# A graph attention layer: one walk over the edges instead of two

### What does this kernel compute?

```python
q, k, v = (x @ W).reshape(n, 8, 16)      # for Wq, Wk, Wv
scores = einsum('ehd,ehd->eh', q[row], k[col]) / 4
smax = segment_max(scores, col)
exp = exp(scores - smax[col])
ssum = segment_sum(exp, col)
out = segment_sum(v[row] * (exp / (ssum[col] + 1e-8))[..., None], col)
attn = out.reshape(n, 128) @ Wo + bo
```

### What does the change do?

The maximum is taken only within a step (128 edges) and its value for each edge is found by short scans of 128 columns over a block of four or two groups. Values are weighed by `exp(score - maximum within the step)` in the gathering ring (now ten groups deep) and multiplied with a one-hot at once, into a PSUM bank; VectorE adds the 144 columns of a step (8 maxima, 8 sums, 128 features) to sums in SBUF. Nodes that lie wholly inside a step are done with that. The first and the last node of each step, which may go on in the neighbouring steps, are left out of the one-hot (`dloc_in`) and are summed by two extra small matmuls per step against mark columns (`ends`); their 880 rows are joined by scans after the walk and added in 32 merge steps. Tables for this are made during the sorting rounds before. The picks by TensorE, `v_park`, the node fetches and the second walk are gone. ScalarE makes all one-hots of the sums. The biases are added by VectorE in the first body.

```diff
+LATE_WEIGH, LATE_SUM, LATE_ADD = 5, 6, 7
+BLOCKS = [range(0, 4), range(4, 8), range(8, 10)]
+NBLK = len(BLOCKS) * BODIES
+SCAN_AT = {4: 0, 8: 1, 0: 2}
+BACK_AT = {5: 0, 9: 1, 3: 2}
+PEN_AT = {2: 0, 6: 1, 9: 2}
+SW = 2 * HEADS + D
+BS = 60
...
-        v_park = nc.dram_tensor("v_park", [NG * P, U * D], F32, kind="Internal").ap()
...
-            def park(k, j, first, last):
...
-                sp.wait_ge(sem(f"gathered{j % RING}"), attended(k, j))
-                sp.dma_start(v_park[bass.DynSlice((k * UNROLL + j) * P, P), :].rearrange("p (u f) -> p u f", u=U),
-                             ring[j % RING]).then_inc(sem(f"parked{j % RING}"), 16)
...
-                sp.dma_start(values[j], v_park[bass.DynSlice((k * UNROLL + j) * P, P), :].rearrange("p (u f) -> p u f", u=U)).then_inc(value_in(j), 16)
-            over_groups(sp, unpark)
...
+            def gather_both(k, j, first, last):
+                if j % RING == 0:
+                    hold(pool, sem("idx_staged"), 2 * k + j // RING + 1, "pool")
+                if not first:
+                    hold(pool, sem("a_summed"), (k - 1) * UNROLL + j + 1, "pool")
+                for u in range(U):
+                    i = j % RING * U + u
+                    pool.indirect_dma_start(of_group(j)[:, u, :], None, qv_rows[:, :],
+                                            bass.IndirectOffsetOnAxis(ap=idx_stage[:, j // RING, i:i + 1], axis=0)
+                                            ).then_inc(sem(f"landed{j}"), 16)
...
-            def by_node(dram, into, turned, store, picked):
-                hold(pool, turned, LB, "pool")
-                pool.dma_start(dram.rearrange("(p s) e -> p (s e)", p=P), by_slot).then_inc(store, 16)
-                hold(pool, store, 16, "pool")
-                for w in range(NW):
-                    pool.indirect_dma_start(into[:, w, :], None, dram[:, :],
-                                            bass.IndirectOffsetOnAxis(ap=slot_row[:, w:w + 1], axis=0)).then_inc(picked, 16)
...
-            by_node(max_rows, m_node3, sem("m_by_slot"), sem("m_stored"), sem("m_picked"))
-            by_node(den_rows, den3, sem("den_by_slot"), sem("den_stored"), sem("den_picked"))
...
+            over_bodies(pool, gather_both)
+            pool.wait_ge(sem("rel_ready"), 1)
+            pool.wait_ge(sem("a_summed"), NG - (UNROLL - 4))
+            for s in range(STEPS2):
+                pool.tensor_scalar(onehot2[:, s * P:(s + 1) * P], iota_node[:, :], rel[:, s:s + 1], None, ALU.is_equal).then_inc(sem("merge_onehot"), 1)
             pool.wait_ge(sem("x1T_mm"), NB)
...
+            def ends_of_steps(r):
+                if r == 1:
+                    v.wait_ge(sem("params_ready"), 6)
+                    step(v.tensor_scalar(firsts_t, dst16, 0.0, 1000.0, ALU.is_lt, ALU.mult))
+                    step(v.tensor_scalar(lasts_t, dst16, float(P), -1000.0, ALU.is_ge, ALU.mult))
...
+                if r == 3:
+                    settle()
+                    step(v.tensor_reduce(first_of, firsts_t, AX.X, ALU.min))
+                    step(v.tensor_reduce(last_of, lasts_t, AX.X, ALU.max))
+                    step(v.tensor_copy(ident16, ident[:, :]))
...
+                if r == 6:
+                    step(v.tensor_tensor(is_first, dst16, cols_over(first_alone), ALU.is_equal))
+                    step(v.tensor_tensor(is_last, dst16, cols_over(last_of), ALU.is_equal))
+                if r == 7:
+                    settle()
+                    step(v.tensor_tensor(at_first, is_first, breaks[:, :, 0:P], ALU.mult))
+                    step(v.tensor_tensor(at_last, is_last, breaks[:, :, 1:P + 1], ALU.mult))
+                    settle()
...
+            def add_biases(j):
+                ws = slice(5 * j % NW, 5 * j % NW + 5)
+                to, row = (h, 0) if j < 5 else (x, 5)
+                v.tensor_tensor(to[:, ws, :], to[:, ws, :], rows[:, row:row + 1, :].to_broadcast([P, 5, D]), ALU.add).then_inc(sem("biases_in"), 1)
...
+            def scan_block(c, n, part):
+                rows_ = len(BLOCKS[c]) * U * HEADS
+                if part == 0:
+                    v.wait_ge(sem("x_turned"), n + 1)
+                    v.wait_ge(sem("pen_here"), n + 1)
+                    v.tensor_tensor_scan(ps[0:rows_, PX + P:PX + 2 * P], pen_here[0:rows_, 0:P], ps[0:rows_, PX:PX + P],
+                                         NONE, ALU.add, ALU.max).then_inc(sem("a_scan"), 1)
+                if part == 1:
+                    hold(v, sem("a_scan"), 2 * n + 1, "v")
+                    if not (isinstance(n, int) and n == 0):
+                        v.wait_ge(sem("turned_back"), n)
+                    v.tensor_tensor_scan(m_local[0:rows_, ::-1], pen_here[0:rows_, 1:P + 1][:, ::-1], ps[0:rows_, PX + P:PX + 2 * P][:, ::-1],
+                                         NONE, ALU.add, ALU.max).then_inc(sem("a_scan"), 1)
+                if part == 2:
+                    hold(v, sem("a_scan"), 2 * n + 2, "v")
+                    v.tensor_tensor(p_local[0:rows_, :], ps[0:rows_, PX:PX + P], m_local[0:rows_, :], ALU.subtract).then_inc(sem("x_less"), 1)
+            def place_max(c, k, n):
+                v.wait_ge(sem("p_placed"), copies_before(k, c) + copies_of(c))
+                s0 = k * UNROLL * U + 16 * c
+                for to, i0 in places_of(c):
+                    m = to.shape[1]
+                    v.tensor_tensor(to[:, :, D - 2 * HEADS:D - HEADS], ps[:, PB_ + i0 * HEADS:PB_ + (i0 + m) * HEADS].rearrange("p (s e) -> p s e", e=HEADS),
+                                    seg_end[:, bass.DynSlice(s0 + i0, m)].unsqueeze(2).to_broadcast([P, m, HEADS]), ALU.mult).then_inc(sem("max_placed"), 1)
+            sum_regs = [v.alloc_register(f"sums{i}") for i in range(RING * U)]
+            def sums_at(g, j):
+                if j % RING == 0:
+                    v.load(sum_regs, step_sums[0:1, bass.DynSlice(g, RING), :].rearrange("a g u -> a (g u)"))
+                return [v.snap(r, min_val=0, max_val=(NW - 1) * SW) for r in sum_regs[j % RING * U:(j % RING + 1) * U]]
+            def take_ends(g, jj, k, j):
+                v.wait_ge(sem("a_summed"), g + 1)
+                chunk = (k if j >= LATE_ADD else k - 1) * 2 + jj // RING
+                src = ps[:, sum_bank(jj, 0):sum_bank(jj, 0) + 2 * BANK].rearrange("p (b c) -> p b c", c=BANK)[:, :, 2 * SW:2 * SW + 12]
+                v.tensor_copy(sums_out[:, bass.DynSlice(chunk, 1), jj % RING * 24:jj % RING * 24 + 24].rearrange("p a (b c) -> p (a b) c", c=12), src).then_inc(sem("sums_out"), 1)
+            def add_step(g, j, u, at):
+                if not (isinstance(g, int) and g == 0 and u == 0):
+                    hold(v, sem("a_added"), g * U + u, "v")
+                c0 = sum_bank(j, u) + u % 2 * SW
+                to = sums[:, bass.DynSlice(at[u], SW)]
+                v.tensor_tensor(to, ps[:, c0:c0 + SW], to, ALU.add).then_inc(sem("a_added"), 1)
...
+            def attend(k, j, first, last, front):
                 g = k * UNROLL + j
-                if not (last and j == UNROLL - 1):
+                scan, back = block_at(SCAN_AT, k, j, first, front), block_at(BACK_AT, k, j, first, front)
+                adding, weighing = late_group(k, j, first, LATE_ADD), late_group(k, j, first, LATE_WEIGH)
+                weighing = weighing if front or j < LATE_WEIGH else None
+                if front and not (last and j == UNROLL - 1):
...
+                if adding:
+                    if first and j == LATE_ADD:
+                        v.wait_ge(sem("a_cleared"), 1)
+                    at = sums_at(*adding)
+                    take_ends(*adding, k, j)
+                    add_step(*adding, 0, at)
...
+                if scan:
+                    scan_block(*scan, 0)
+                if front:
+                    if not (first and j == 0):
+                        v.wait_ge(sem("a_score"), g)
+                    v.wait_ge(sem(f"landed{j}"), (k + 1) * 16 * U)
+                    v.wait_ge(sem("a_k"), g + 1)
+                    v.tensor_tensor(product.rearrange("p (u f) -> p u f", u=U), ps[:, j % 2 * BANK:j % 2 * BANK + U * D].rearrange("p (u f) -> p u f", u=U),
+                                    of_group(j)[:, :, 0:D], ALU.mult).then_inc(sem("a_prod"), 1)
+                if adding:
+                    add_step(*adding, 1, at)
...
+                if adding:
+                    add_step(*adding, 1, at)
+                if scan:
+                    scan_block(*scan, 1)
+                if front:
+                    hold(v, sem("a_prod"), g + 1, "v")
+                    v.tensor_reduce(score[:, j * U * HEADS:(j + 1) * U * HEADS], product.rearrange("p (g d) -> p g d", d=HD),
+                                    AX.X, ALU.add).then_inc(sem("a_score"), 1)
+                if adding:
+                    add_step(*adding, 2, at)
+                if scan:
+                    scan_block(*scan, 2)
+                if back:
+                    place_max(back[0], k - 1 if back[0] == 2 else k, back[1])
```

(174 more changed lines are left out.)

762 lines of the change are left out of this document (339 added, 423 removed).

### What does the profiler show before the change?

The page is one execution under the profiler, slowest core; times in us unless marked ns, Lnnn a source line. Parts: engine busy times, 40 slices in busy tenths (PEclk is TensorE's granted clock), DMA queues, the critical chain, the costliest instruction groups (busy, mean ns, idle before and its releaser), DMA issues.

```text
span 2085.8 us, 39217 instructions
## 1 busy us (share of the span) xinstructions
PE 1597.5 (77%) x11413; PEld 1430.6 (69%) x11414; DVE 1398.7 (67%) x2632; ACT 466.5 (22%) x974; POOL 882.6 (42%) x890
## 2 busy tenths in 40 slices
PE   4564799997477777767735877859988888888886
PEld 2333688885466666666634767559988888888885
DVE  5756688866465455455579788486768777677774
ACT  1234333326100000000002676530011111111112
POOL 1000000000777777777742640100007777777773
PEclk9855799998788888888866999979998999999998
DMA  3112455542667767776731775004434444444442
GB/s 86 64 52 81 159 167 163 172 135 71 167 170 197 187 189 189 187 192 187 187 92 42 226 210 154 1 1 126 143 108 122 123 118 122 116 114 121 115 118 69
DMA packets 307583, 273.68 MB, mean 131 GB/s; under 512 B 36327, under 2 KB 286726, under 8 KB 307222
## 3 DMA queue, kind: packets, MB, share of 16 engines
q1 hardware_dynamic: 273110, 188.12, 30.9%
q0 software_dynamic: 34368, 84.21, 15.5%
HBM read 201.88 MB, written 70.32 MB: 131 GB/s over the span
## 4 chain that ended last, share of the span: by engine, by line
PE 19%; POOL 11%; DVE 9%; issue 9%; DMA 2%; ACT 1%; POOLq 0%; DVEq 0%; ACTq 0%
POOL gath L696 11%; PE ps L2153 6%; PE ps L1896 5%; PE ps L2164 2%; DMA gath<-h_rows,idx_stage 2%; DVE scratch L1327 1%; PE ps L1909 1%; PE ps L2132 1%; PE ps L2125 1%; PE ps L2179 1%; DVE stat L803 1%; DVE gath L1550 1%; DVE qkv L485 1%; DVE key L1318 0%; PE ps L2116 0%
## 5 line engine op out<-in xcount | busy, mean ns | idle before, releaser
L696 POOL DMA_INDIRECT gath<-qv_rows,idx_stage x420 | 407.8, 971 | 636.6 <-DMA qv_rows<-qkv 509.0
L696 POOL DMA_INDIRECT gath<-h_rows,idx_stage x385 | 372.1, 967 | 342.4 <-DMA h_rows<-h 225.3
L2044 PE MATMUL ps<-qkv,scratch 128*128 128x256 f32 x1000 | 278.9, 438 | 109.9 <-DVE scratch L1271 109.9
L2164 PE MATMUL ps<-h,scratch 128*128 128x128 f32 x2750 | 318.8, 276 | 4.3 <-DVE scratch L1526 3.9
L2164 PEld LDWEIGHTS ps<-h,scratch 128*128 128x128 f32 x2750 | 313.7, 193 | 5.4 <-DVE scratch L1526 4.8
L2044 PEld LDWEIGHTS ps<-qkv,scratch 128*128 128x128 f32 x1000 | 215.2, 222 | 147.4 <-issue 106.8
L1526 DVE TENSOR_TENSOR scratch<-score,ps 128x3200 f32<-128x3200 f32 x55 | 191.7, 3487 | 74.0 <-PE ps L2179 71.4
L1289 DVE TENSOR_TENSOR hT<-ps,gath 128x512 f32<-128x512 f32 x110 | 75.8, 689 | 225.3 <-PE ps L2059 123.3
L1649 ACT ACTIVATE qkv<-ps 128x800 uint16 x152 | 127.2, 837 | 267.9 <-PE ps L1983 267.9
L2179 PE MATMUL ps<-onehot,gath 128*128 128x128 f32 x880 | 121.7, 286 | 64.0 <-DVE onehot L825 44.3
L1100 DVE TENSOR_TENSOR onehot<-iota,score 128x1024 f16<-128x1024 f16 (+1 forms) x254 | 151.4, 637 | 25.5 <-PE ps L1983 23.6
(11 more groups left out here) (313 smaller groups left out, 2041.5 us busy)
## 6 DMA issues: line engine op xcount, KB each, us to landing
gath<-sums_rows SPq DMA_DIRECT2D x200, 200.0 KB, 2.9
sums_rows<-qkv SPq DMA_DIRECT2D x152, 200.0 KB, 1.9
v_park<-gath SPq DMA_DIRECT2D x110, 256.0 KB, 3.4
gath<-v_park SPq DMA_DIRECT2D x110, 256.0 KB, 3.9
gath<-in_edge_attr SPq DMA_DIRECT2D x440, 64.0 KB
onehot<-dst_rows SPq DMA_DIRECT2D x110, 128.0 KB
gath<-qv_rows,idx_stage POOLq DMA_INDIRECT x420
gath<-h_rows,idx_stage POOLq DMA_INDIRECT x385
```

The source lines that it names most:

```text
L696: pool.indirect_dma_start(gath[:, i, 0:width], None, table[:, :], bass.IndirectOffsetOnAxis(ap=idx_stage[:, j // RING, i:i + 1], axis=0)). ...
L2044: i = pe.matmul(ps[:, at:at + 2 * D], pick_home[place][:, b * P:(b + 1) * P], qkv3[:, b, 0:2 * D], start=b == 0, stop=b == NW - 1)
L2164: i = pe.matmul(ps[:, B7:B7 + D], sel_home[home][:, b * P:(b + 1) * P], h[:, b, :], start=b == 0, stop=b == NW - 1)
```

### What were the times without the change?

| | us |
|---|---|
| median of 3 runs | 2085.92 (2085.64 to 2087.66) |
| the profiled execution, and its span | 2087.41, 2085.8 |
| busy: PE, PEld, DVE, ACT, POOL | 1597.5, 1430.6, 1398.7, 466.5, 882.6 |
| first gather of the attention walk begins, its last ends | 517.35, 1051.5 |
| DVE busy in 1000 to 1050 us | 25.54 |
| L1327, a scan of 3584 columns on DVE, six of them | 7.62 to 7.70 |
| L1345, a scan of 128 columns | 0.41 |
| L1292, the reduction of 512 columns | 0.69 |
| second walk, TensorE's first and last group | 1139.7 to 1287.0 |
| L1896, 40 matmul passes (128x128 f32) of the second walk | 4.73 |

### What did the forecast say?

The prediction took VectorE, at about 5.2 us a group against the gathers' 5.0, to bound the fused walk. Its terms, 2086 - 237 + 50 + 66 + 8, gave 1973 us, with stalls 1985 us, range 1940 to 2045.

### Did it help?

New time over old: 0.950, so faster.

The changed kernel takes 1984.1 us (median of 4 runs, 1972.3 to 1990.6) against 2086.1 us before (2085.6 to 2087.7, 4 runs): ratio 0.950, 95% interval 0.946 to 0.953. The kernel before repeats within 2 us, the changed one only within 18 us. The execution that was profiled is the fastest of the four, 1972.3 us.

What follows compares the result with a forecast made beforehand.

Steps and rivals of the forecast that it cites:

- what goes away: Between the first walk's end and the output product: scans, DRAM trips and second walk removed, 230 us, plus 7 of output products.
- VectorE becomes the bottleneck of the walk: In the fused walk: VectorE at about 5.2 us a group, just past the gathers' 5.0, making the walk 50 us longer.
- the 20 gathers that came back: In the walk: the picks through TensorE go, so 20 gathers return at 1.25 us each, 25 us.
- what stands behind the walk: After the walk: drain, turning and joining of end rows, merge steps, factors and node-sum products add 66 us.
- Merging: Behind the walk: 32 serial merge steps of about 0.4 us, 13 us.
- factors: Behind the walk: computing the factors takes 5 us.
- products: Behind the walk: products of the node sums take 13 us.
- The drain of the last groups: Directly behind the walk: a drain of six groups takes 20 us.
- turning and joining: Behind the walk: turning and joining the end rows takes 15 us.
- 12 for stalls: Across the kernel: some stalls among four engines in lockstep raise the forecast from 1973 to 1985 us.
- the tables during the sorting rounds: In the sorting rounds before the walk: making the additional tables adds 8 us.
- The way to a slower kernel: Fused body with waits on TensorE and ScalarE at 6.4 us a group: kernel about 2110 us; chance of slower 0.06.

### Why was the prediction right in its sum and wrong in two of its steps?

Forecast were 1985 us (1940 to 2045); measured were 1984.1 and, again, 1977.7. That near a hit is partly luck: two steps missed by 23 us each, and the errors cancel.

**Right: what goes away.** The prediction took 237 us for the stretch between the end of the first walk and the output product (scans, trips through DRAM, second walk). In the trace that stretch is 238.3 us long before and 89.1 us after. This is the main cause of the measured outcome: 149.2 us less behind the walk, for 27.5 us more in it, 3.0 us more before it and 3.6 us more after the attention, together -115.1 us between the two profiled executions.

**Wrong: that VectorE becomes the bottleneck of the walk.** The step put VectorE at 5.2 us a group, just past the gathers' 5.0, and the walk at +50 us. VectorE is busy 3.65 us a group, and the walk grew by 27.5 us, of which 25 are the 20 gathers that came back instead of the picks (20 x 1.25). Two things were off: the durations of single rows were added up to 4.5 us (those measured add up to 4.33), though neighbours that do not wait for each other start 0.06 to 0.09 us before the end of the one before them (0.60 us from start to start for a duration of 0.69), and another 0.6 to 0.8 us were put on top for gaps that the interleaving of the adds leaves out. With three gathers instead of four a group took 4.1 us, with all of VectorE's work in it. With a second reduction on VectorE for every group, and the key matmuls done twice in both kernels compared, the kernel took 1975.0 us, 6.7 us more than without that reduction; a full VectorE would have given 55 to 66 us more.

**What sets the walk instead.** GpSimd's gathers, 1.25 us each, as before. With three gathers instead of four a group the kernel took 1899.9 us, 78 to 84 us less, and TensorE then set the pace, busy for 349 of 350 us. The prediction gave TensorE no time of its own, and TensorE was the nearer rival. It needs 3.8 us a group at its full clock, 2.4 GHz (4.1 on average with the turnings of the scores), and 7.0 at half, 1.2 GHz, and the gathers want 5.0. While it keeps up it waits for gathers; then the records show the clock at half, it falls behind and eats from the ten-group ring, catches up at full clock, and waits again. Mean clock in the walk: 0.81. Nearly all of it is hidden, by the ring as I read it: from the first gather to the end of the last the profiled walk took 562.4 us and another 568.4, against 559.2 with the small matmuls for the end nodes left out. What is left over is the drain and the scatter, 18 us in one set of runs and 9 in another where the kernel before has 2 and 7. That the scatter comes from TensorE's clock is argued and not shown: in the first set the mean clocks are 0.846 to 0.856, and the slowest execution has the highest. With the key matmuls done twice, more work on TensorE, the clock in the walk was 0.99 and the kernel took 1968.4 us, 9 to 16 us less, within 5 us.

Behind the start of the walk, from 562 us to the last landing, the clock falls nine times. Six times it stays at 0.50 for 20 to 41 us, and each time TensorE had waited in the few microseconds before, as in 765 to 776 us; inside these stretches it is busy for 97 to 100% of the time. Three times it is back after 4 us, and before these TensorE had been busy without pause for more than 10 us. With the key matmuls done twice only such short falls are left between 580 and 1094 us. What ends a long stretch was not tested.

The Trainium skill, page "TensorE: Matmul & The Clock Gate", section "HAM oscillation — how this bites in real kernels", describes matmul bursts that wait for transfers and so begin at the lower level again and again. The trace agrees in part: 0.81 with waits for gathers, 0.99 to 1.00 in the two kernels in which TensorE had hardly any (0.9 us idle of 450, and of 350), and the long stretches at half clock begin behind waits. But the page's bursts are short, and here TensorE goes on at half clock for 20 to 41 us of nearly unbroken work. The doubled keys change two things at once, the idle time and the amount of matmul work; with three gathers no matmul was added and the clock was 1.00 too, up to 973 us. So the waits are the likeliest reason, but they are not shown to be the only one: with three gathers the clock then fell to 0.50 for the rest of the walk behind a single wait of 0.33 us.

**Wrong in size: what stands behind the walk.** The term was 66 us and it measured 89.1. Merging (13 forecast, 13.8 measured), factors (5 and 4.9) and products (13 and 10.4) came near it. The drain of the last groups, put at 20 us, took 35.8, and turning and joining, put at 15, took 24.3. Nearly all of the drain, and 21 of those 24.3 us, run on TensorE at half clock (0.50 to 0.53 in the records): a step of the drain takes 1.23 us there, and four steps a group for six groups are 29 us; the rest is 3 us ahead of them, 1 us of turning and 2 us of last adds. At full clock a step takes 0.72 us, by which the same 24 steps would be 17 us, an estimate. Without the small matmuls for the end nodes, 0.45 us of each such step, the drain took 21.6 us and the kernel 1954.5 us.

**The terms as sums.** Forecast: -237 + 50 + 66 + 8, and 12 for stalls, -101 us. The profiled execution: -238.3 + 27.5 + 89.1 + 3.0 + 3.6 = -115.1 us. The walk was 23 us too dear, the tail 23 us too cheap, and the tables during the sorting rounds, put at 8 us, show as 3.0. The 12 us for stalls have no counterpart in the profiled execution, which is the fastest; that the median lies 12 us above it, in the scatter, is a coincidence of size. The way to a slower kernel that the prediction named, waits between the engines at 6.4 us a group, did not occur: waits of VectorE for TensorE are there (32 us before the copy of the end sums in 450 us), but the gathers hardly felt them, with ten groups of ring in between.

### What carries over to other kernels?

For a fused loop, price every engine at both of TensorE's clocks before naming the bottleneck: 3.8 us a group looked comfortable under the gathers' 5.0, 7.0 was not, and the ten-group ring, as I read it, made the mean count; a shorter ring was not tried. Add VectorE's operations by their distance from start to start in a busy stretch, not by their durations. Price a serial tail on TensorE at half clock too: here a drain put at 20 us took 35.8, most of it at 0.50.

### What was not expected of the hardware?

More matmul work made the kernel faster: eight key matmuls a group instead of four, 1968.4 us against 1977.7 and 1984.1.

The busy share in the records does not tell the clock. With the keys done twice TensorE is recorded as busy for all of 1080 to 1115 us, yet the clock is 0.98 up to 1095 and 0.50 after it; the key matmuls had ended at about 1086 us, and nearly only the sums of a step, with two small matmuls of 2 and 4 columns behind each, were left. With three gathers the clock fell to 0.50 at 973 us with key matmuls still going on until about 1012 us, so their end is not the only way to it. Why it fell was not tested.

With the end matmuls left out TensorE was busy for 65 of 100 us at 0.78, about the clock that it has in the changed kernel with 98 of 100; there too the busy share says little about the clock.
